# Gated cross-attention block: the probabilities of two batches transposed in 32x32 squares and exchanged through DRAM, one row operand moved to PSUM, loads and engine orders changed

## The chip, the cores and the metric

One Trainium2 chip, one core of it. The metric is the device time of one launch in microseconds (us); the kernel before takes 123.71 us (median of 3 runs, 123.65 to 123.78). TensorE (PE) does the matmuls, VectorE (DVE), ScalarE (ACT) and GpSimd (POOL) the work between them; SyncE (SP) issues nearly all DMAs.

## The reference, cut to what matters

`x` has 4 batches of 512 rows by 512 columns, `ctx` 4 batches of 512 by 256. Everything is float32.

```python
query  = einsum('bnc,dc->bnd', ctx, Wq) + bq
key    = einsum('bnc,dc->bnd', ctx, Wk) + bk
att    = softmax(einsum('bnd,bmd->bnm', query, key), axis=-1)
y      = einsum('bln,bmn->blm', layernorm(x), att)
x1     = x + tanh(g_xattn) * y
xn     = (x1 - mean(x1)) * rsqrt(var(x1) + eps) * ln_weight + ln_bias
f      = einsum('bsk,ok->bso', xn, sign(weight)) * max(abs(weight)) * gamma + beta
out    = x1 + tanh(g_ffn) * f
```

`y` contracts over the column of `att`. TensorE contracts over partitions, so `att`, which softmax leaves with its rows on partitions, has to be transposed before it is used.

## The kernel before, in words

A batch is four tiles `t` of 128 rows. Every operand of a matmul is held as a rounded part (`hi`, type fp32r) and a remainder (`lo`); a product is three matmuls (hi·hi, hi·lo, lo·hi), or two where the other side is exact (the signs of `weight`).

Per batch, on TensorE (function `back`, which runs a part of batch `b` and the front of batch `b + 1` together): `scores(b, t)` is 3 matmuls into `ps_score`; `turn_prob(b, t)` transposes a tile of probabilities, 4 matmuls of 128 columns by the identity; `attend(b, t)` is 12 matmuls of 512 columns into `ps_y`; `turn_ffn(b, t)` transposes the centred tile `zw`; `feed(b, t)` is 8 matmuls of 512 columns into `ps_ffn`.

Between them: DVE takes the row maximum (`row_max`), the reciprocal of the row sum (`invert`), the `lo` parts of the transposed tiles (`turned_prob_lo`, `turned_ffn_lo`), the residual add (`add_y`), the mean and the centred tile (`mean_x1`, `centre`), statistics of two tiles of `x` (`stats_x`) and the scaling of the second product (`scale_ffn`). ACT takes the exponentials (`exps`), their division (`normalise`), the `hi` parts, the squares and the other statistics. POOL takes the `lo` parts of the transposed `x` (`split_xt`), the two last adds (`add_shift`, `add_ffn`) and the powers. SP loads and stores.

The order on each engine is written out by hand, one list per engine (L480 to L530 for TensorE, L627 for ACT, L794 for DVE, L1010 for POOL, L286 for SP), and semaphores join them. Engines take their instructions strictly in that order, SP its DMAs too. The probabilities of batches 1 to 3 go through TensorE like this:

```python
turn(prob_bank(b, t), prob[:, t, :], pt_ready)                      # TensorE, L425
nc.scalar.activation(pt_hi[:, :, t * P:(t + 1) * P], ...)           # ACT, L617
nc.vector.tensor_tensor(pt_lo[:, :, cols], ..., ALU.subtract)       # DVE, L771, reads PSUM
```

and the centred tile is made by DVE with both large operands in SBUF: `in0=x1_buf`, `in1=ln_w` (L764).

Of the kernel before, what the change touches and what calls it, by code (L numbers as in the profile page):

```python
# [5 lines left out]
def flamingo_block_kernel(nc, x, x_t, ctx_t, g_xattn, g_ffn, wq_t, bq, wk_t, bk,  # L6
# [17 lines left out]
    P = 128  # L24
# [9 lines left out]
    HALF = T // 2  # L34

    es = ExitStack()
    with es:
# [96 lines left out]
        rows_in = sem("rows_in")  # L134
        swap_in = sem("swap_in")
# [42 lines left out]
        prob_done = sem("prob_done")  # L178
        xt_hi_done = sem("xt_hi_done")
# [56 lines left out]
        def _(sp):  # L236
# [38 lines left out]
            for t in range(T):  # L275
                load_x(1, t)

# [15 lines left out]
            for b in range(1, B - 1):  # L293
                store(b - 1, 1)
                load_next(b, 0)
                store(b - 1, 2)
                load_next(b, 1)
                store(b - 1, T - 1)
                for t in range(2, T):
                    load_next(b, t)  # L300
                store(b, 0)
            for t in range(1, T):
                store(B - 2, t)
# [17 lines left out]
        def _(pe):  # L321
            def last_projection(terms, js):
# [4 lines left out]
                for n in terms:  # L327
                    if n == 2:
                        pe.wait_ge(ctx_lo_done, i + 1)
                    for j in js:  # L330
                        w_hi, w_lo = ((wq_hi, wq_lo), (wk_hi, wk_lo))[j]
                        for k in range(KC):
                            mm = pe.matmul(proj_bank[B - 1][j][:, :], (w_hi, w_lo, w_hi)[n][:, k, :],  # L333
                                           (ctx_hi, ctx_hi, ctx_lo)[n][:, i, k, :],
# [38 lines left out]
            def scores(b, t):  # L373
# [21 lines left out]
            def early_projections(b):  # L395
# [3 lines left out]
                for n in range(3):  # L399
                    if n == 2:  # L400
                        pe.wait_ge(ctx_lo_done, b)
                    for j, (w_hi, w_lo) in enumerate(((wq_hi, wq_lo), (wk_hi, wk_lo))):
                        for k in range(KC):
                            mm = pe.matmul(proj_bank[b][j][:, :], (w_hi, w_lo, w_hi)[n][:, k, :],  # L404
                                           (ctx_hi, ctx_hi, ctx_lo)[n][:, b - 1, k, :],
# [73 lines left out]
            def back(b):  # L479

                if is_first(b):
                    scores(b + 1, 0)
                attend(b, 1)
                if is_first(b):
                    sum_bias()
                scores(b + 1, 1)
# [22 lines left out]
                feed(b, 3)  # L509

            def last(b):
# [10 lines left out]
                t = T - 1  # L522
# [31 lines left out]
            for b in range(B - 1):  # L554
                back(b)
            last(B - 1)

        @block.scalar
        def _(act):
# [13 lines left out]
            def exps(b, t):  # L573
                act.wait_ge(max_done, T * b + t + 1)
# [46 lines left out]
            def turned_ffn_hi(b, t):  # L621
                act.wait_ge(zt_ready, T * b + t + 1)
# [504 lines left out]
```

## Time and profile before

| | |
|---|---|
| time, median of 3 runs | 123.71 us |
| profiled execution, span of its instructions | 121.7 us |
| PE busy | 117.5 us (97%) |
| DVE busy | 94.9 us (78%) |
| ACT busy | 85.8 us (71%) |
| POOL busy | 96.5 us (79%) |
| TensorE's granted clock | 9 (90% of full speed or more) in each of the 40 slices |
| DMA | 17.15 MB, mean 141 GB/s |

The profile shows one execution. Its span begins with the first instruction and ends with the last DMA; the time of a run is 2.0 us more than this span (123.71 less 121.7), which lies around it and which no view shows. Four batches pass one after another; the stretch from 45.9 to 70.9 us, and that from 70.9 to 95.9, are two such stages of 25.0 us.

### The profile page before, as it was taken

How to read it: one execution, taken by the hardware profiler on the slowest of the kernel's cores; microseconds unless marked ns; L12 is line 12 of the kernel's file. 1: busy time of each engine (PE TensorE's matmuls, PEld its weight loads, DVE VectorE, ACT ScalarE, POOL GpSimd, SP SyncE). 2: the span in 40 equal slices, each digit the busy share in tenths (PEclk: the TensorE clock that was granted, in tenths of full speed). 3: DMA queues.
4: the chain of work that ended last, by engine and by line, in shares of the span. 5: the costliest groups of instructions: out<-in, count | busy, mean ns of one | idle time of the engine just before them, and what ended most of it. 6: DMA issues, size and time to landing. Idle time of an engine off the chain costs nothing.

```text
span 121.7 us, 1899 instructions
## 1 busy us (share of the span) xinstructions
PE 117.5 (97%) x568; PEld 95.4 (78%) x568; DVE 94.9 (78%) x190; ACT 85.8 (71%) x183; POOL 96.5 (79%) x111
## 2 busy tenths in 40 slices
PE   7999999999999999999999999999999999999980
PEld 6478888888887988878889888878888888888870
DVE  0178989987996995699957992998859948988991
ACT  3454899999999979267998794469997972245200
POOL 2249999929079989999985999994748999999970
PEclk9999999999999999999999999999999999999999
DMA  3999699743562320027761302557000013220045
GB/s 104 338 337 342 195 404 370 257 143 107 137 187 108 96 76 5 3 104 270 270 218 32 140 5 86 169 176 240 18 0 5 5 57 115 86 86 0 0 153 192
DMA packets 10109, 17.15 MB, mean 141 GB/s; under 512 B 1522, under 2 KB 2036, under 8 KB 10100
## 3 DMA queue, kind: packets, MB, share of 16 engines
q1 hardware_dynamic: 9808, 16.78, 40.4%
q10 hardware_dynamic: 292, 0.26, 0.7%
q8 instruction: 4, 0.07, 0.2%
q14 instruction: 5, 0.04, 0.1%
HBM read 12.59 MB, written 4.19 MB: 138 GB/s over the span
## 4 chain that ended last, share of the span: by engine, by line
PE 96%; DVE 2%; issue 0%
PE ps_y L446 37%; PE ps_ffn L459 23%; PE ps_score L381 7%; PE ps_turn L413 6%; PE ps_score L413 3%; PE ps_score L536 3%; PE ps_y L413 3%; PE ps_ffn L348 2%; PE ps_turn L333 2%; PE ps_y L404 2%; PE ps_ffn L404 2%; PE ps_score L390 1%; PE ps_turn L381 1%; PE ps_y L528 1%; PE ps_ffn L475 1%; PE ps_ffn L357 1%
## 5 line engine op out<-in xcount | busy, mean ns | idle before, releaser
L951 POOL TENSOR_TENSOR xt_lo<-xt_raw,xt_hi 128x512 fp32r<-128x512 f32 x16 | 22.0, 1380 | 5.6 <-ACT xt_hi L587 3.2
L446 PE MATMUL ps_y<-pt_hi,xt_hi 128*128 128x512 f32 x64 | 18.0, 402 | 0.0
L446 PE MATMUL ps_y<-pt_hi,xt_lo 128*128 128x512 f32 x64 | 17.5, 395 | 0.0
L446 PE MATMUL ps_y<-pt_lo,xt_hi 128*128 128x512 f32 x64 | 17.5, 395 | 0.0
L459 PE MATMUL ps_ffn<-w_sign,zt_hi 128*128 128x512 f32 x60 | 17.2, 408 | 0.0
L459 PE MATMUL ps_ffn<-w_sign,zt_lo 128*128 128x512 f32 x60 | 16.5, 396 | 0.0
L575 ACT ACTIVATE prob<-ps_score,neg_max 128x512 f32<-128x512 f32 x14 | 9.5, 681 | 9.9 <-DVE neg_max L723 9.9
L446 PEld LDWEIGHTS ps_y<-pt_hi,xt_lo 128*128 128x128 f32 x64 | 12.0, 188 | 2.9
L446 PEld LDWEIGHTS ps_y<-pt_lo,xt_hi 128*128 128x128 f32 x64 | 12.0, 188 | 2.9
L790 DVE SCALAR_TENSOR_TENSOR ffn<-ps_ffn,rstd,gain 128x512 f32<-128x512 f32 x14 | 10.4, 745 | 4.6 <-PE ps_ffn L459 3.1
L446 PEld LDWEIGHTS ps_y<-pt_hi,xt_hi 128*128 128x128 f32 x64 | 11.7, 188 | 2.4
L459 PEld LDWEIGHTS ps_ffn<-w_sign,zt_lo 128*128 128x128 f32 x60 | 11.3, 188 | 2.8
L623 ACT ACTIVATE zt_hi<-ps_turn 128x512 fp32r<-128x512 f32 x16 | 9.5, 593 | 4.9 <-PE ps_turn L413 4.7
L963 POOL TENSOR_TENSOR x<-x,shift 128x512 f32<-128x512 f32 x8 | 10.3, 1292 | 2.3 <-ACT unread L606 2.2
L776 DVE TENSOR_TENSOR zt_lo<-ps_turn,zt_hi 128x512 fp32r<-128x512 f32 x16 | 10.9, 682 | 1.5 <-ACT zt_hi L623 1.3
L459 PEld LDWEIGHTS ps_ffn<-w_sign,zt_hi 128*128 128x128 f32 x60 | 10.6, 189 | 1.9
L764 DVE SCALAR_TENSOR_TENSOR zw<-ctx_sb,neg_mean,ln_w 128x512 f32<-128x512 f32 x8 | 11.3, 1408 | 0.2
L968 POOL TENSOR_TENSOR x<-x,ffn 128x512 f32<-128x512 f32 x8 | 11.3, 1412 | 0.0
L581 ACT ACTIVATE prob<-prob,row_inv 128x512 f32<-128x512 f32 x16 | 11.0, 716 | 0.0
L963 POOL TENSOR_TENSOR ctx_sb<-ctx_sb,shift 128x512 f32<-128x512 f32 x8 | 10.3, 1291 | 0.0
L723 DVE TENSOR_REDUCE neg_max<-ps_score 128x1 f32<-128x512 f32 x14 | 9.5, 682 | 1.0 <-PE ps_score L381 0.7
L606 ACT ACTIVATE unread<-ctx_sb,neg_mean 128x512 f32<-128x512 f32 x8 | 5.8, 724 | 5.8 <-DVE neg_mean L759 5.8
(192 smaller groups left out, 273.3 us busy)
## 6 DMA issues: line engine op xcount, KB each, us to landing
xt_raw<-in_x_t_dram SPq DMA_DIRECT2D x16, 256.0 KB, 2.9
ctx_sb<-in_ctx_t_dram SPq DMA_DIRECT2D x8, 256.0 KB, 5.1
x_sb<-in_x_dram SPq DMA_DIRECT2D x8, 256.0 KB, 4.6
ctx_sb<-in_x_dram SPq DMA_DIRECT2D x8, 256.0 KB, 5.7
out_dram<-x SPq DMA_DIRECT2D x8, 256.0 KB, 2.0
out_dram<-ctx_sb SPq DMA_DIRECT2D x7, 256.0 KB, 2.0
w_raw<-in_weight_t_dram SPq DMA_DIRECT2D x4, 256.0 KB, 6.9
ln_w<-in_ln_weight_dram SPq DMA_DIRECT2D x1, 256.0 KB, 5.8
```

The source lines that it names most:

```text
L381: mm = pe.matmul(score_bank(b, t)[:, :], lhs[:, b, t * P:(t + 1) * P], rhs[:, b, :], start=(i == 0), stop=(i == 2))
L413: mm = pe.transpose(bank[:, k * P:(k + 1) * P], src[:, k * P:(k + 1) * P], ident[:, :])
L446: mm = pe.matmul(ps_y[t % 2][:, :], lhs[:, t, k, :], rhs[:, k, :], start=(k == 0 and i == 0), stop=(k == KN - 1 and i == 2))
L459: mm = pe.matmul(ps_ffn[(t + 1) % 2][:, :], lhs[:, t % 2, k, :], w_sign[:, k, :], start=(k == 0 and i == 0), stop=(k == KN - 1 and i == 1))
L575: nc.scalar.activation(prob[:, t, :], score_bank(b, t)[:, :], ACT.Exp, bias=neg_max[:, t:t + 1], accum_out=row_sum[:, t:t + 1])\
L581: nc.scalar.activation(prob[:, t, :], prob[:, t, :], ACT.Copy, scale=row_inv[:, t:t + 1]).then_inc(prob_done, 1)
L764: nc.vector.scalar_tensor_tensor(out=zw[:, t, :], in0=x1_buf[b % 2][:, t, :], scalar=neg_mean2[:, t:t + 1], in1=ln_w[:, :], op0=ALU.add, o ...
L776: nc.vector.tensor_tensor(zt_lo[:, t % 2, :, :], ps_turn[t % 2][:, :].rearrange("p (k m) -> p k m", k=KN), zt_hi[:, t % 2, :, :].bitcast(f ...
L790: nc.vector.scalar_tensor_tensor(out=ffn[:, t, :], in0=ps_ffn[(t + 1) % 2][:, :], scalar=rstd2[:, t:t + 1], in1=gain[:, :], op0=ALU.mult, ...
L951: nc.gpsimd.tensor_tensor(xt_lo[:, t, :, :], xt_raw[:, t, :, :], xt_hi[:, t, :, :].bitcast(f32), ALU.subtract).then_inc(xt_lo_done, 1)
L963: nc.gpsimd.tensor_tensor(x1_buf[b % 2][:, t, :], x1_buf[b % 2][:, t, :], shift[:, :], ALU.add).then_inc(x1b_done, 1)
L968: nc.gpsimd.tensor_tensor(x1_buf[b % 2][:, t, :], x1_buf[b % 2][:, t, :], ffn[:, t, :], ALU.add)\
```

## The change

For batches 2 and 3 the transposition of the probabilities leaves TensorE. DVE transposes each tile in 32x32 squares (`square_blocks`, one instruction a tile, SBUF to SBUF into the space of `w_raw`); SP writes the squares of a pair of tiles to DRAM with four DMAs of 32 partitions each (`swap_write`), and reads them back with one DMA, so that the squares are on the right partitions (`swap_read`); ACT and DVE make the `hi` and `lo` parts from SBUF for a whole pair (`exchanged_prob_hi`, `exchanged_prob_lo`). So that what comes back lies well, the query rows of these batches are taken in another order in the projection (`in_pairs`), and the first attended tile of each of these batches is computed in two halves (`attend_in_pairs`), whose operand and result are four runs of 64 columns. `ln_w` is copied to the bank `ps_turn[1]` once, and `centre` reads it there; the transposes of `zw` then use `ps_turn[0]` (some `ps_score`). At the start `gates` and `lnb_col` are loaded ahead of most of `ctx`, and the transposed `x` ahead of `x`. All engines' lists are written anew, with a list of their own (`back_exchange`) for the stages that prepare batches 2 and 3.

```diff
@@ loads at the start
             load_ctx(0)
             sp.dma_start(wq_sb[:, :, :], ...)
-            load_ctx(1)
-            for b in range(2, B):
-                load_ctx(b)
-            for t in range(T):
-                load_x(0, t)
             sp.dma_start(gates[:, 0:1], ...)
             sp.dma_start(gates[:, 1:2], ...)
+            load_ctx(1)
             sp.dma_start(lnb_col[:, :], ln_bias_t[:, :]).then_inc(gates_in, 16)
+            for b in range(2, B):
+                load_ctx(b)
             for t in range(T):
                 load_xt(0, t)
+            for t in range(T):
+                load_x(0, t)
@@ SP
+            def swap_write(b, h):
+                i = b - FIRST_SWAP
+                sp.wait_ge(blocks_done, T * i + HALF * (h + 1))
+                for a in range(A):
+                    sp.dma_start(swap[i, h, :, :, a, :, :].rearrange("c i k m -> i c k m"),
+                                 blocks[a * SQ:(a + 1) * SQ, h, :, :, :]).then_inc(swap_out[i][h], 16)
+            def swap_read(b, h):
+                i = b - FIRST_SWAP
+                sp.wait_ge(swap_out[i][h], 16 * A)
+                if i > 0:
+                    sp.wait_ge(pt_lo_done, pair_count(b - 1, h))
+                sp.dma_start(pt_raw[:, h, :, :, :].rearrange("p a k m -> p (a k m)"),
+                             swap[i, h].rearrange("c i a k m -> (c i) (a k m)")).then_inc(swap_back[i][h], 16)
@@ TensorE
+            def attend_in_pairs(b):
+                ...
+                for h in range(2):
+                    pe.wait_ge(pt_hi_done, pair_count(b, h))
+                    for i, (lhs, rhs) in enumerate(((xt_hi, pt_hi), (xt_lo, pt_hi), (xt_hi, pt_lo))):
+                        if i == 2:
+                            pe.wait_ge(pt_lo_done, pair_count(b, h))
+                        for k in range(KN):
+                            mm = pe.matmul(pair_columns(ps_y[0][:, :], h), lhs[:, 0, k, :],
+                                           pair_columns(rhs[:, k, :], h), ...)
+            def back_exchange(b):
+                scores(b + 1, 2)
+                attend(b, 1)
+                scores(b + 1, 3)
+                turn_ffn(b, 0)
+                attend(b, 2)
+                turn_ffn(b, 1)
+                attend(b, 3)
+                feed(b, 0)
+                if b + 2 < B:
+                    scores(b + 2, 0)
+                turn_ffn(b, 2)
+                feed(b, 1)
+                turn_ffn(b, 3)
+                feed(b, 2)
+                feed(b, 3)
+                attend_in_pairs(b + 1)
+                ...
@@ ACT
             nc.scalar.activation(w_sign[:, :, :], w_raw[:, :, :], ACT.Sign)...
+            act.wait_ge(ln_w_in, 16)
+            act.wait_ge(proj_lo, 8)
+            nc.scalar.activation(ps_turn[1][:, :], ln_w[:, :], ACT.Copy).then_inc(ln_w_moved, 1)
+            def exchanged_prob_hi(b, h):
+                act.wait_ge(swap_back[b - FIRST_SWAP][h], 16)
+                act.wait_ge(y_ready, T * b)
+                nc.scalar.activation(pt_hi..., pt_raw[:, h, :, :, :]..., ACT.Copy)...
@@ DVE
             def centre(b, t):
...
-                                               in1=ln_w[:, :], op0=ALU.add, op1=ALU.mult)\
+                                               in1=ps_turn[1][:, :], op0=ALU.add, op1=ALU.mult)\
+            def square_blocks(b, t):
+                dve.wait_ge(prob_done, T * b + t + 1)
+                if b > FIRST_SWAP:
+                    dve.wait_ge(swap_out[b - 1 - FIRST_SWAP][t // HALF], 16 * A)
+                ...
+                nc.vector.transpose(squares[:, :, :, t % HALF, :],
+                                    prob[:, t, :].rearrange("p (k c i) -> p k c i", k=KN, c=A)).then_inc(blocks_done, 1)
+            def exchanged_prob_lo(b, h):
+                dve.wait_ge(pt_hi_done, pair_count(b, h))
+                ...
+                nc.vector.tensor_tensor(columns[0], pt_raw[:, h, :, :, :]..., columns[1].bitcast(f32), ALU.subtract)...
```

TensorE, the end of the stage that prepares batch 2, before: `ident,prob` rows are the transposes of probabilities, `ident,zw` those of the centred tile, `w_sign` rows are `feed`, `ps_y<-pt` rows `attend`.

```order
L413 MATMUL ps_turn<-ident,zw 128x128 x4
L413 MATMUL ps_score<-ident,prob 128x128 x8
L413 MATMUL ps_y<-ident,prob 128x128 x4
L459 MATMUL ps_ffn<-w_sign,zt_hi 128x512 x4
L459 MATMUL ps_ffn<-w_sign,zt_lo 128x512 x4
L413 MATMUL ps_y<-ident,prob 128x128 x4
```

The same place in the program of after, from the transpose of the last centred tile to the first attended tile of batch 2.

```order
L489 MATMUL ps_turn<-ident,zw 128x128 x4
L556 MATMUL ps_ffn<-w_sign,zt_hi 128x512 x4
L556 MATMUL ps_ffn<-w_sign,zt_lo 128x512 x4
L556 MATMUL ps_ffn<-w_sign,zt_hi 128x512 x4
L556 MATMUL ps_ffn<-w_sign,zt_lo 128x512 x4
L524 MATMUL ps_y<-pt_hi,xt_hi 128x4x64 x4
L524 MATMUL ps_y<-pt_hi,xt_lo 128x4x64 x4
L524 MATMUL ps_y<-pt_lo,xt_hi 128x4x64 x4
```

The 16 transposes of probabilities are gone, the first attended tile stands behind all four `feed`s, and its matmuls are 256 columns in four runs (the second half, three more such rows, follows).

DVE, in the same stage of after, from the last row maximum of batch 2 (`neg_max`) on; `w_raw<-prob` are the squares, `zt_lo` the remainder of a transposed centred tile.

```order
L893 TENSOR_REDUCE neg_max<-ps_score 128x1
L929 TENSOR_SCALAR neg_mean<-sum 128x1
L934 SCALAR_TENSOR_TENSOR zw<-ctx_sb,neg_mean,ps_turn 128x512
L962 TENSOR_TENSOR zt_lo<-ps_turn,zt_hi 128x512
L944 STREAM_TRANSPOSE w_raw<-prob 128x4x4x32
L898 RECIPROCAL row_inv<-row_sum 128x1
L944 STREAM_TRANSPOSE w_raw<-prob 128x4x4x32 x2
L922 SCALAR_TENSOR_TENSOR ctx_sb,sum<-ps_y,y_scale,ctx_sb 128x512
L962 TENSOR_TENSOR zt_lo<-ps_turn,zt_hi 128x512
```

The squares stand in the middle of the stage, where before the remainders of the probabilities stood at its end; the residual add (`ctx_sb,sum`) and the next `zt_lo` are behind the last two. At the end of the stage DVE's list of after goes on like this (`ctx_hi` is the space that the read from DRAM fills):

```order
L893 TENSOR_REDUCE neg_max<-ps_score 128x1
L962 TENSOR_TENSOR zt_lo<-ps_turn,zt_hi 128x512
L951 TENSOR_TENSOR pt_lo<-ctx_hi,pt_hi 128x16x64 x2
L976 SCALAR_TENSOR_TENSOR ffn<-ps_ffn,rstd,gain 128x512 x2
L922 SCALAR_TENSOR_TENSOR x,sum<-ps_y,y_scale,x_sb 128x512
```

The two remainders of the pairs, from SBUF and 1024 elements each, stand between the last `zt_lo` of batch 1 and its last two scalings.

SP, the first exchange in the list of after, with the loads and stores around it:

```order
L281 DMA out_dram<-x 128x512
L313 DMA prob_swap<-w_raw 32x4x256 x8
L322 DMA ctx_hi<-prob_swap 128x1024 x2
L277 DMA ctx_sb<-in_x_dram 128x512
L274 DMA xt_raw<-in_x_t_dram 128x512
L281 DMA out_dram<-x 128x512
```

Eight writes and two reads are put into SP's list; the loads of two tiles for later batches and the last store of batch 0 stand behind them.

## Rows read from the trace of the kernel before

**Rows 1.** Page, part 1: busy time, share of the span, instructions.
```profile
PE 117.5 (97%) x568; PEld 95.4 (78%) x568; DVE 94.9 (78%) x190; ACT 85.8 (71%) x183; POOL 96.5 (79%) x111
```
**Rows 2.** Waits, TensorE's only row: total us, times, longest.
```profile
PE ps_score L536 <- PEq L1116: 0.8, 1, 0.8
```
**Rows 3.** Chain that ended last, in order of time: start us, us, what.
```profile
14.43 2.79 PE ps_ffn L404 x12
...
29.72 0.44 PE ps_turn L413 x4
...
59.87 1.87 PE ps_ffn L459 x8
61.73 2.79 PE ps_y L446 x12
64.53 0.44 PE ps_turn L413 x4
64.97 0.87 PE ps_score L413 x8
65.84 0.44 PE ps_y L413 x4
...
70.90 0.69 PE ps_score L381 x3
...
116.36 0.95 PE ps_y L528 x8
```
**Rows 4.** Windows, one stage: length, busy PE, PEld, DVE, ACT, POOL, clock, DMA.
```profile
70.90:95.90 25.00, 25.00 (x126) 20.44 (x125) 19.80 (x41) 19.67 (x45) 19.89 (x24) 1.00 0.26 85
```
**Rows 5.** DVE's groups by shape: busy us, mean ns, idle before.
```profile
L790 DVE SCALAR_TENSOR_TENSOR ffn<-ps_ffn,rstd,gain 128x512 f32<-128x512 f32 x14 | 10.4, 745 | 4.6 <-PE ps_ffn L459 3.1 <-POOL rstd L1007 1.5
L723 DVE TENSOR_REDUCE neg_max<-ps_score 128x1 f32<-128x512 f32 x14 | 9.5, 682 | 1.0 <-PE ps_score L381 0.7 <-PE ps_score L390 0.3
L771 DVE TENSOR_TENSOR pt_lo<-ps_score,pt_hi 128x512 fp32r<-128x512 f32 x8 | 5.4, 682 | 0.0
L742 DVE BATCH_NORM_STATS2 st<-x_sb 128x6 f32<-128x512 f32 x6 | 4.1, 682 | 0.0
...
L905 DVE TENSOR_TENSOR wk_lo<-wk_sb,wk_hi 128x256 fp32r<-128x256 f32 x1 | 0.4, 420 | 0.0
```
**Rows 6.** DVE's timeline, centred tiles of batch 2: start us, us, what.
```profile
77.75 1.81 DVE L764 SCALAR_TENSOR_TENSOR zw<-x,neg_mean,ln_w 128x512 f32<-128x512 f32 x1
...
80.99 1.51 DVE L764 SCALAR_TENSOR_TENSOR zw<-x,neg_mean,ln_w 128x512 f32<-128x512 f32 x1
...
87.54 0.73 DVE L764 SCALAR_TENSOR_TENSOR zw<-x,neg_mean,ln_w 128x512 f32<-128x512 f32 x1
```
**Rows 7.** POOL's timeline, at 12, 78 and 79 us.
```profile
12.31 2.40 POOL L956 TENSOR_TENSOR ctx_lo<-ctx_sb,ctx_hi 128x1024 fp32r<-128x1024 f32 x1
...
77.71 1.30 POOL L968 TENSOR_TENSOR ctx_sb<-ctx_sb,ffn 128x512 f32<-128x512 f32 x1
78.96 1.75 POOL L951 TENSOR_TENSOR xt_lo<-xt_raw,xt_hi 128x512 fp32r<-128x512 f32 x1
```
**Rows 8.** ACT's groups by shape.
```profile
L581 ACT ACTIVATE prob<-prob,row_inv 128x512 f32<-128x512 f32 x16 | 11.0, 716 | 0.0
...
L587 ACT ACTIVATE xt_hi<-xt_raw 128x512 fp32r<-128x512 f32 x12 | 7.1, 619 | 0.0
```
**Rows 9.** ACT's timeline, at 25 us.
```profile
24.95 1.91 ACT L700 ACTIVATE w_sign<-w_raw 128x2048 fp32r<-128x2048 f32 x1
```
**Rows 10.** Page, part 6, DMA issues: count, KB each, median us from issue to landing.
```profile
xt_raw<-in_x_t_dram SPq DMA_DIRECT2D x16, 256.0 KB, 2.9
...
x_sb<-in_x_dram SPq DMA_DIRECT2D x8, 256.0 KB, 4.6
```
**Rows 11.** DMA issues, answer by line: median us to landing.
```profile
h_swap<-shift_h SPq DMA_DIRECT2D x2, 128.0 KB, 2.3
```
**Rows 12.** SP's timeline: two issues of the exchange at 30 us.
```profile
30.53 1.17 SPq L289 DMA_DIRECT2D h_swap<-shift_h  x2
```

More of the change, by code:

```diff
@@ L178, in flamingo_block_kernel @@
         prob_done = sem("prob_done")
+        blocks_done = sem("blocks_done")
+        swap_out = [[sem(f"swap_out{b}_{h}") for h in range(2)] for b in range(FIRST_SWAP, B)]
+        swap_back = [[sem(f"swap_back{b}_{h}") for h in range(2)] for b in range(FIRST_SWAP, B)]
         xt_hi_done = sem("xt_hi_done")
@@ L292, in _ @@
             store(0, 0)
[L293 to L303, printed above, removed]
+            load_next(1, 0)
+            store(0, 1)
+            load_next(1, 1)
+            store(0, 2)
+            swap_write(2, 0)
+            swap_write(2, 1)
+            swap_read(2, 0)
+            swap_read(2, 1)
+            load_next(1, 2)
+            store(0, 3)
+            load_next(1, 3)
+            store(1, 0)
+            load_next(2, 0)
+            load_next(2, 1)
+            store(1, 1)
+            load_next(2, 2)
+            store(1, 2)
+            store(1, 3)
+            swap_write(3, 0)
+            swap_write(3, 1)
+            swap_read(3, 0)
+            swap_read(3, 1)
+            store(2, 0)
+            load_next(2, 3)
+            store(2, 1)
+            store(2, 2)
+            store(2, 3)
             store(B - 1, 0)
@@ L321, in _, with in_pairs @@
         def _(pe):
+            def in_pairs(tile, outer):
+                return tile.rearrange(f"p ({outer} j) -> p t a j", t=T, a=A)
             def last_projection(terms, js):
@@ L332, in last_projection @@
                         for k in range(KC):
[L333 to L334 removed]
+                            bank = proj_bank[B - 1][j][:, :]
+                            rows = (ctx_hi, ctx_hi, ctx_lo)[n][:, i, k, :]
+                            mm = pe.matmul(in_pairs(bank, "t a") if j == 0 else bank, (w_hi, w_lo, w_hi)[n][:, k, :],
+                                           in_pairs(rows, "a t") if j == 0 else rows,
                                            start=(n == 0 and k == 0), stop=(n == 2 and k == KC - 1))
@@ L403, in early_projections @@
                         for k in range(KC):
-                            mm = pe.matmul(proj_bank[b][j][:, :], (w_hi, w_lo, w_hi)[n][:, k, :],
-                                           (ctx_hi, ctx_hi, ctx_lo)[n][:, b - 1, k, :],
+                            bank = proj_bank[b][j][:, :]
+                            rows = (ctx_hi, ctx_hi, ctx_lo)[n][:, b - 1, k, :]
+                            paired = j == 0 and b >= FIRST_SWAP
+                            mm = pe.matmul(in_pairs(bank, "t a") if paired else bank, (w_hi, w_lo, w_hi)[n][:, k, :],
+                                           in_pairs(rows, "a t") if paired else rows,
                                            start=(n == 0 and k == 0), stop=(n == 2 and k == KC - 1))
@@ L482, in back @@
                     scores(b + 1, 0)
+                scores(b + 1, 1)
                 attend(b, 1)
@@ L553, in _ @@
             attend(0, 0)
-            for b in range(B - 1):
+            for b in range(FIRST_SWAP - 1):
                 back(b)
+            for b in range(FIRST_SWAP - 1, B - 1):
+                back_exchange(b)
             last(B - 1)
@@ L704, in _ @@
                 nc.scalar.activation(xt_hi[:, t, :, :], xt_raw[:, t, :, :], ACT.Copy).then_inc(xt_hi_done, 1)
-            for b in range(B - 1):
+            for b in range(FIRST_SWAP - 1):
                 back(b)
+            for b in range(FIRST_SWAP - 1, B - 1):
+                back_exchange(b)
             square_x1(B - 1, 0)
@@ L940, in _ @@
             mean_x1(0, 0)
-            dve.wait_ge(rows_in, 48)
+            dve.wait_ge(ln_w_moved, 1)
             centre(0, 0)
-            for b in range(B - 1):
+            for b in range(FIRST_SWAP - 1):
                 back(b)
+            for b in range(FIRST_SWAP - 1, B - 1):
+                back_exchange(b)
             last(B - 1)
@@ L1081, in _ @@
             pool.wait_ge(shift_done, 4)
-            for b in range(B - 1):
+            for b in range(FIRST_SWAP - 1):
                 back(b)
+            for b in range(FIRST_SWAP - 1, B - 1):
+                back_exchange(b)
             last(B - 1)
```

225 lines of the change are left out of this document (183 added, 42 removed).

## Prediction

> **What bounds the kernel now.** I read the page's busy shares first [rows 1]: PE 97%, the others 71 to 79%. Then the waits [rows 2]: PE has one row, 0.8 us at the very start, so nothing later makes it wait. The chain in order of time [rows 3] says the same: piece after piece of PE, each starting where the last ended (64.53 + 0.44 is 64.97). The window of one stage [rows 4] closes it: PE busy 25.00 of 25.00 us, its granted clock 1.00 (2.4 GHz), DVE 19.80, ACT 19.67, POOL 19.89. So a microsecond taken from PE's list is a microsecond of the kernel, as long as nobody else becomes late; and a wait newly put in front of PE is lost in full. The sum is made against the profiled execution, span 121.7 us, plus the 2.0 that lie around it, 123.7, which is the median too.
>
> **What PE loses and gains.** Before, one batch's probabilities cost 8 transposes in 0.87 us and twice 4 in 0.44 (the pieces at 64.97 and 65.84, and a second like the latter behind a feed [rows 3]), 1.75 us. Two batches: 3.50 us go. Added: the first attended tile of each, 12 matmuls of 512 columns in 2.79 us (the piece at 61.73 [rows 3]), becomes 24 of 256. The last product of the kernel already runs 256 columns, each with its own weights, 8 in 0.95 us (at 116.36 [rows 3]), 0.119 us each, so 24 take 2.85: +0.06, twice +0.12. Scores, feeds and other turns are only moved. PE's list is 3.38 us shorter; with no wait anywhere, 123.71 - 3.38 = 120.33. The runs of 64 columns (32 in the projections) have no row; at worst such a matmul costs what one of 512 does (0.233 us), at best nothing; I take nothing, since the bytes are the same.
>
> **What DVE gets.** Gone: four remainders of probabilities per stage, 0.68 each (L771 [rows 5]), 2.73. Added: four square transposes. No row shows one; it handles 512 elements, SBUF to SBUF. The nearest row is the one-input statistics from SBUF, 0.68 (L742 [rows 5]); below, a pass of two elements at once could make it about 0.4; above, twice a pass, 1.36. I take 0.68: 2.73. Added: two remainders of 1024 elements with both inputs in SBUF. 256 such take 0.42 (L905 [rows 5]), 512 elements 0.68, so 0.26 per 256 more: 1.21 each, 2.42 for two.
>
> The centred tiles show what two SBUF inputs cost beside POOL: 0.73 us when alone, 1.81 and 1.51 when POOL's instructions run beside them [rows 6], and POOL's instruction next to one is 1.75 where another is 1.30 [rows 7]. By the Trainium skill's page "SBUF — State Buffer", section "Who interferes with whom", the port pair that DVE and GpSimd share is an exclusive lock, which a DVE instruction with two SBUF inputs takes against a GpSimd one that reads SBUF; the 1.81 against 0.73 agrees. It speaks for one half of this change and against the other. With `ln_w` in PSUM the tile should cost what the like instruction from PSUM does, 0.75 (L790 [rows 5]): 1.81 + 1.51 - 2 x 0.75 = 1.8 us less in this stage. The pair remainders now have two SBUF inputs, and each may take 1.08 more (1.81 - 0.73).
>
> DVE per stage: 19.80 - 2.73 - 1.83 + 2.73 + 2.42 = 20.4 us, with both extra waits 22.6. PE's stage is 25.00 - 1.75 + 0.06 = 23.3. So DVE has room, but its spare goes from 5.2 us to 2.9, at worst 0.7.
>
> **ACT and POOL.** ACT's copies of the pairs: 512 take 0.62 (L587 [rows 8]) and 2048 take 1.91 [rows 9], so 1024 take about 1.05, two 2.1, for four smaller ones of about 0.62: nothing added. POOL gets no work. The copy of `ln_w` (0.62) stands behind `w_sign`, which ends at 26.86 [rows 9]: 27.5, centred by 28.2; PE turns that tile at 29.72 [rows 3], and the scores moved ahead of it only change places with those behind. Cost 0, cover 1.5 us; but DVE's list of batch 0 stands behind this wait, up to 1.91 + 0.62 = 2.5 us late. The loads: `gates` and `lnb_col` are three small issues ahead of `ctx`; an issue is about 0.6 us (two in 1.17 [rows 12]), so later `ctx` comes up to 1.8 us later. POOL's remainder of batch 2 ends at 12.31 + 2.40 = 14.71 [rows 7]; PE wants it two thirds into the 2.79 us from 14.43, at 16.29 [rows 3]. Cover 1.6: cost 0 taken, 0.2 at worst.
>
> **The exchange.** From the end of the last scores of the stage PE has: three `turn`s and one more (4 x 0.44), two attends (2 x 2.79), four feeds (4 x 1.87), in the first exchange one scores (0.69) [rows 3] = 15.5 us, then the first half (1.43) before it needs the second pair: 16.9 us for batch 2, 16.2 for batch 3. In that time: row maximum 0.68 [rows 5], exponential 0.72, a square 0.72, two divisions 1.43 (L581 [rows 8], taken for all passes of that shape), the last square transpose 0.68: 4.2. Then SP: the first four writes are out, the last four issue in 4 x 0.58 [rows 12] = 2.3; they land in 2.3 like the exchange of 128 KB in the profile [rows 11], at worst 4.6 like the loads at the start [rows 10]. The read, 0.58 to issue, moves 512 KB: between one 256 KB load, 2.9 [rows 10], and twice that, 5.8; I take 4.4, the middle, since part of a load's time does not grow with it. ACT's copy 1.05. Sum 14.9 us (13.4 to 18.6). It is there 2.0 us early for batch 2, 1.3 early for batch 3: hidden. On SP it stands ahead of the loads of two `x` tiles and one store, whose users come a stage later. If ACT has to wait for the read, the copies of `x_t`, the biases and the next exponential behind it in its list wait too, so the cover once gone costs PE one for one.
>
> **What I add.** Nothing that I can point to stops PE, but every list is new, DVE's spare is halved and the remainders of the pairs stand at the end of its stage, right ahead of PE's use. I take 0.5 us in all, between nothing and about 1.2 (one extra lock of 1.08 that reaches PE): 120.8.
>
> **The rivals.**
> - *The first batches stall.* Batches 0 and 1 have no exchange, yet their order is new and had no wait to lose. For: DVE up to 2.5 us late behind `ln_w` in batch 0. Against: 1.5 us of cover at the first turn. Half of the 2.5 reaching PE is 1.25: 121.6.
> - *The exchange comes late.* With writes landing in 4.6 and the read in 4.4 to 5.8 the chain is 17.2 to 18.6, in the middle 17.9: late by 1.0 and 1.7. 120.3 + 2.7 = 123.0. For: eight issues and two landings in series, each read behind all eight writes on SP. Against: the DMA share of the second stage is 0.26 [rows 4], so the start's 4.6 is a crowded number.
> - *DVE becomes the bound* (the other side). Place: the two stages with squares. Transposes at 1.36 add 2.7, two locks 2.2, so DVE needs 25.3 in a stage of 23.3: 2.0 each, 120.3 + 4.0 = 124.3, slower. It decides against the change from 25.0 us of DVE in a stage, 1.7 above PE's. For: the lock is in the trace. Against: it takes both bounds at once; one alone stays at 23.1 or 22.6.
> - *Matmuls with four runs are slow.* At 0.233 instead of 0.119, 24 cost 2.7 more, two batches 5.5: 125.8, slower; it decides from 0.07 us more per matmul. For: no row has such a result. Against: runs of 64 are long. The Trainium skill, "SBUF — State Buffer", section "Door 1: The DMA port swizzle", holds that PSUM's lines are 8 bytes and that any non-contiguous PSUM pattern slows matmuls significantly; by it this would be the case, if whole lines inside a run did not save it, and no run here shows that yet.
>
> **Chances.** Forecast (120.2 to 121.6) 0.54; first batches 0.15; exchange late 0.13, of it 0.08 faster, 0.03 the same, 0.02 slower; DVE 0.13, of it 0.03 the same, 0.10 slower; slow matmuls 0.05. Faster by over 0.2% (what this measurement can tell apart, 0.25 us): 0.54 + 0.15 + 0.08 = 0.77; within it 0.06; slower 0.02 + 0.10 + 0.05 = 0.17. The range, 120.0 to 123.4, leaves out the DVE and matmul cases and the late end of the exchange, a little under 2 in 10.
>
> **What would show it.** PE: about 114 us busy, no transposes of probabilities in batches 2 and 3, first attended tiles of these at 2.85 us, the waits list with under a microsecond in all; a PE row waiting on ACT `pt_hi` means the exchange, on DVE `pt_lo` or `zt_lo` the DVE case. DVE: squares at 0.68, centred tiles all near 0.75, pair remainders 1.2 to 2.3. DMA: writes landing in under 3 us, reads in under 5. Wrong would be: a PE wait of over 1 us ahead of a first attended tile, squares over 1.2, or 256-column matmuls further apart than 0.13.

## The result, and the profile after

The changed kernel takes 122.66 us (median of 20 runs, 121.83 to 122.97), the kernel before 123.24 in the same comparison (20 runs, 122.64 to 123.93): ratio 0.9942, 95% interval 0.9923 to 0.9962. That is faster by 0.6%, where 2.4% was forecast (120.8 against 123.71, which is 0.5 us above the median of these 20 runs). The profiled execution has a span of 121.1 us (121.7 before). Ratios leave out slow executions: four of the twelve of the kernel with `x` behind `x_t` below, at a granted clock of 0.986, and one of the twelve of the kernel with loads on ACT's queue; the medians count them.

The page of the changed kernel, busy times, against [rows 1]:

```profile
PE 115.1 (95%) x560; PEld 92.3 (76%) x560; DVE 91.0 (75%) x194; ACT 86.4 (71%) x180; POOL 94.7 (78%) x111
```

PE is 2.4 us less busy than before, and its share falls from 97 to 95%: it now waits. TensorE's waits of the changed kernel, against the single row of [rows 2] (total us, times, longest), and then the waits of DVE and POOL between 8 and 24 us:

```profile
PE ps_ffn L489 <- DVE q_lo L904: 0.9, 1, 0.9
PE ps_score L655 <- PEq L1366: 0.8, 1, 0.8
PE ps_ffn L417 <- DMA wk_sb<-in_wk_t_dram: 0.3, 1, 0.3
PE ps_score L454 <- ACT prob L698: 0.3, 1, 0.3
PE ps_ffn L480 <- POOL ctx_lo L1186: 0.3, 1, 0.3
```

```profile
POOL ctx_hi L1299 <- DMA ctx_sb<-in_ctx_t_dram: 3.7, 1, 3.7
DVE st L912 <- DMA x_sb<-in_x_dram: 3.2, 1, 3.2
```

Four of the five PE rows stand ahead of the first attended tile, and the one of 0.8 was there before the change. The chain that ended last, which in [rows 3] was PE piece after piece, runs in the changed kernel through the load of `x` and through an exchange (start us, us, what):

```profile
8.84 6.30 DMA x_sb<-in_x_dram
15.16 0.69 DVE st L912
...
20.05 0.63 PE ps_ffn L489 x4
...
63.68 2.62 DMA prob_swap<-w_raw
66.32 7.12 DMA ctx_hi<-prob_swap
...
74.95 1.94 ACT x_sb L735 x3
```

DVE's statistics wait for `x`, which is now loaded behind `x_t`; the roundings `q_lo` stand behind them in DVE's list, and PE waits for these. At 66 us a read of the exchange takes 7.1 us, where the median of the four is 4.4.

A row of waits counts only the time in which PE shows no work at all; what a late operand costs is read from the starts of PE's pieces. Here are the product of batch 2 that needs POOL's remainder of `ctx`, and the transposes that come behind DVE's `q_lo`, first in the changed kernel and then in the kernel before:

```profile
15.26 0.63 PE L480 MATMUL ps_ffn<-ctx_hi,wk_lo 128*128 128x512 f32 x2
16.16 0.74 PE L480 MATMUL ps_ffn<-ctx_lo,wq_hi 128*128 128x512 f32 x2 [0.28 <-POOL ctx_lo L1186]
...
18.54 0.64 PE L402 MATMUL ps_turn<-ctx_hi,wq_lo 128*128 128x512 f32 x2
20.05 0.63 PE L489 MATMUL ps_ffn<-ident,prob 128*128 128x128 f32 x4 [0.87 <-DVE q_lo L904]
```

```profile
15.67 0.63 PE L404 MATMUL ps_ffn<-ctx_hi,wk_lo 128*128 128x512 f32 x2
16.13 0.63 PE L404 MATMUL ps_ffn<-ctx_lo,wq_hi 128*128 128x512 f32 x2
...
18.41 0.62 PE L333 MATMUL ps_turn<-ctx_hi,wq_lo 128*128 128x512 f32 x2
18.87 0.60 PE L413 MATMUL ps_ffn<-ident,prob 128*128 128x128 f32 x4
```

From start to start these take 0.90 us instead of 0.46, and 1.51 instead of 0.46. Added up in this way over all pieces from the first projection of batch 1 to the first attended tile, POOL's late remainders cost PE 0.8 us and DVE's late `q_lo` 1.1.

The cleanest reading is by two windows: from the first early projection of batch 1 to the first attended tile (the same 53 or so matmuls in both kernels), and from there to the end. Columns as in [rows 4]: window, length, busy PE, PEld, DVE, ACT, POOL, clock, DMA. The kernel before:

```profile
11.47:21.61 10.14, 10.14 (x53) 8.41 (x52) 8.96 (x21) 9.46 (x22) 9.65 (x9) 1.00 0.89 312
21.61:121.70 100.09, 96.63 (x482) 79.38 (x480) 81.10 (x159) 71.69 (x154) 81.66 (x92) 1.00 0.31 107
```

The changed kernel:

```profile
10.79:22.82 12.03, 10.88 (x53) 8.10 (x52) 8.51 (x21) 9.59 (x23) 11.62 (x9) 1.00 1.04 378
22.82:121.10 98.28, 94.48 (x474) 76.94 (x472) 77.74 (x163) 72.16 (x151) 79.97 (x93) 1.00 0.46 147
```

The second window is 1.81 us shorter. The first is 1.89 us longer, and eats that. What is left of the gain in these two executions is the 0.68 us by which the first window began earlier. I do not count that as an effect of the change: over the 14 profiles of this study the window began anywhere from 10.29 to 12.26 us, 10.29 to 11.83 without the one experiment that made it late, the same matmuls ahead of it. So these two profiles show what was gained and lost, but not the 0.6% of the medians.

### The profile page after: what moved, and what is told of

It reads as the page before. It is cut to its first block, busy times and chain, and to the rows that moved or that the text cites. A ratio compares the mean times of both kernels' runs of the same rounds, so it can differ in the third digit from the quotient of the medians.

```text
span 121.1 us, 1944 instructions
## 1 busy us (share of the span) xinstructions
PE 115.1 (95%) x560; PEld 92.3 (76%) x560; DVE 91.0 (75%) x194; ACT 86.4 (71%) x180; POOL 94.7 (78%) x111
## 4 chain that ended last, share of the span: by engine, by line
PE 63%; DMA 13%; SPq 9%; DVE 7%; ACT 2%; issue 2%; DVEq 1%; ACTq 0%
PE ps_y L543 28%; PE ps_ffn L556 17%; DMA ctx_hi<-prob_swap 6%; PE ps_score L454 5%; DMA x_sb<-in_x_dram 5%; PE ps_turn L489 3%; SPq L270 3%; SPq L313 2%; PE ps_y L524 2%; DMA prob_swap<-w_raw 2%; SPq L274 2%; PE ps_score L489 2%; ACT x_sb L735 2%; DVE st L912 2%; PE ps_turn L402 2%
## 5 line engine op out<-in xcount | busy, mean ns | idle before, releaser
L543 PE MATMUL ps_y<-pt_hi,xt_hi 128*128 128x512 f32 x56 | 15.8, 404 | 0.0
L543 PE MATMUL ps_y<-pt_hi,xt_lo 128*128 128x512 f32 x56 | 15.4, 396 | 0.0
L543 PE MATMUL ps_y<-pt_lo,xt_hi 128*128 128x512 f32 x56 | 15.3, 395 | 0.0
L543 PEld LDWEIGHTS ps_y<-pt_hi,xt_lo 128*128 128x128 f32 x56 | 10.5, 188 | 2.7 <-POOL xt_lo L1181 0.2
L543 PEld LDWEIGHTS ps_y<-pt_lo,xt_hi 128*128 128x128 f32 x56 | 10.5, 188 | 2.6
L748 ACT ACTIVATE zt_hi<-ps_turn 128x512 fp32r<-128x512 f32 x13 | 7.7, 595 | 6.6 <-PE ps_turn L489 6.5
L543 PEld LDWEIGHTS ps_y<-pt_hi,xt_hi 128*128 128x128 f32 x56 | 10.0, 188 | 1.9
L922 DVE SCALAR_TENSOR_TENSOR ctx_sb<-ps_y,y_scale,ctx_sb 128x512 f32<-128x512 f32 x8 | 6.0, 745 | 4.9 <-PE ps_y L543 4.4
L962 DVE TENSOR_TENSOR zt_lo<-ps_turn,zt_hi 128x512 fp32r<-128x512 f32 x13 | 8.9, 685 | 0.6 <-ACT zt_hi L748 0.6
L489 PE MATMUL ps_turn<-ident,zw 128*128 128x128 f32 x52 | 7.8, 273 | 0.0
```

Source lines behind the costliest of these rows:

```text
L489: mm = pe.transpose(bank[:, k * P:(k + 1) * P], src[:, k * P:(k + 1) * P], ident[:, :])
L543: mm = pe.matmul(ps_y[t % 2][:, :], lhs[:, t, k, :], rhs[:, k, :], start=(k == 0 and i == 0), stop=(k == KN - 1 and i == 2))
L748: nc.scalar.activation(zt_hi[:, t % 2, :, :], turn_bank(b, t)[:, :].rearrange("p (k m) -> p k m", k=KN), ACT.Copy)\
L962: nc.vector.tensor_tensor(zt_lo[:, t % 2, :, :], turn_bank(b, t)[:, :].rearrange("p (k m) -> p k m", k=KN), zt_hi[:, t % 2, :, :].bitcast( ...
```

## The experiments

Two theories. **Start:** the new order of the loads costs PE 1.5 to 1.9 us ahead of the first attended tile, and the forecast saving is there behind it. **Exchange:** the read that shares the DMA engines with what SP issues behind it costs PE 1.2 us. The rival to both: PE's saving is not there. All ratios are to the kernel before, with 95% intervals; the changed kernel's is 0.9942.

### The old load order

```diff
 load_ctx(0); wq
-gates x2; load_ctx(1); lnb_col; load_ctx(2), (3)
-load_xt(0, t) x4; load_x(0, t) x4
+load_ctx(1), (2), (3); load_x(0, t) x4
+gates x2; lnb_col; load_xt(0, t) x4
```

> The changed kernel, with the loads at the start issued in the order of the kernel before (ctx, then x, then gates and lnb, then xt). Theory: the new load order costs 1.9 us between the first early projection of batch 1 and the first attended tile (12.03 us there against 10.14 before), so this kernel is 1.5 to 1.9 us faster than the changed one: ratio to the kernel before about 0.980 (0.977 to 0.984) where the changed one had 0.994; DVE's first statistics wait for x less than 0.5 us (3.15), PE's waits for q_lo and ctx_lo go. Rival A: the start of the two profiles differs only by chance of the clock's level in the first 10 us, and the load order is free: ratio 0.992 to 0.996. Rival B: PE's own saving of 3.4 us is not there: ratio 0.992 to 0.996 although the waits go.

Measured: 120.43 us, ratio 0.9783 (0.9750 to 0.9816). Run again later:

> The changed kernel with the old load order once more, beside the next three on the same chip. 0.978 if the first result holds (0.975 to 0.982); the stretch from the first early projection to the first attended tile 10.1 to 10.9 us, depending on whether ACT's tanh has to wait for lnb.

120.89 us, 0.9814 (0.9766 to 0.9862). The windows of that second run:

```profile
10.95:21.11 10.16, 10.16 (x53) 8.42 (x52) 9.01 (x21) 9.49 (x23) 9.67 (x9) 1.00 0.92 304
21.11:119.10 97.99, 94.29 (x474) 77.09 (x472) 77.41 (x163) 72.14 (x151) 80.20 (x92) 0.99 0.49 154
```

The first window is what it was before the change (10.14), and the second 2.1 us shorter (2.5 in the first run: 97.62). The loads alone held back 1.6 to 2.0 us, and the kernel with the old order takes about the forecast's 120.8. In the first of the two runs the first window was 10.89 us, since ACT's tanh had to wait 1.2 us for `lnb_col`, which landed 8.2 us after its issue; in the second it took 7.2.

### The new load order on the kernel before

> The kernel before with only the loads at the start in the order of the changed kernel. Theory (the new order costs PE 1.5 to 1.9 us wherever it stands): stretch from the first early projection to the first attended tile 11.6 to 12.1 us instead of 10.14, ratio 1.012 to 1.016, and DVE waits about 3 us for x. Rival (the loss belongs to the changed lists of the engines and not to the loads): ratio 0.998 to 1.003.

Measured: 124.60 us, ratio 1.0119 (1.0087 to 1.0152). The waits of this run from 8 to 24 us, and its windows:

```profile
POOL ctx_hi L1051 <- DMA ctx_sb<-in_ctx_t_dram: 3.5, 1, 3.5
DVE st L742 <- DMA x_sb<-in_x_dram: 2.6, 1, 2.6
...
PE ps_ffn L413 <- DVE q_lo L734: 1.0, 1, 1.0
```

```profile
11.17:22.69 11.52, 10.48 (x54) 8.26 (x52) 8.51 (x21) 9.60 (x23) 11.04 (x10) 1.00 1.05 372
22.69:122.80 100.11, 96.63 (x482) 79.39 (x480) 81.15 (x159) 71.72 (x154) 81.68 (x92) 0.99 0.30 103
```

The first window grows by 1.38 us and the second not at all (100.11, 100.09). So the loads cost time whatever kernel stands behind them. By starts of PE's pieces 1.2 us of it is `q_lo`, and POOL's remainders are only 0.15, where they were 0.8 in the changed kernel. The ratio is at the lower end of the expected 1.012 to 1.016.

### Which of the loads

`x` behind `x_t`, gates and `lnb_col` late as before (the edit is shown against the old load order):

```diff
 load_ctx(0); wq; load_ctx(1), (2), (3)
-load_x(0, t) x4; gates x2; lnb_col; load_xt(0, t) x4
+load_xt(0, t) x4; load_x(0, t) x4; gates x2; lnb_col
```

> The changed kernel with gates and lnb behind x as in the kernel before, but x still behind xt. Theory (x behind xt does most of it, since DVE's statistics wait 3.15 us for x, and q_lo of the second projection stands behind them): DVE's wait shrinks only by the three issues, about 1.4 us, to some 1.7; POOL's ctx comes 1.4 us earlier, PE's waits for ctx_lo go; the time is 0.4 to 1.0 us above that of the old order, ratio about 0.985 to 0.989. Rival (gates and lnb ahead of ctx do it all): same time as with the old order, within 0.3 us.

Measured: 123.40 us, 0.9993 (0.9955 to 1.0030): no gain is left. My expectation missed, and so did the rival. DVE's wait for `x` did shrink, to 1.3 us, but the gates now land last, and ACT's tanh stands ahead of a rounding in ACT's list. ACT's timeline in this run:

```profile
18.95 0.20 ACT L852 ACTIVATE tanh_g<-gates 128x2 f32<-128x2 f32 x1 [2.68 <-DMA lnb_col<-in_ln_bias_t_dram]
```

DVE's `q_lo` waits 2.0 us for that rounding and PE 1.9 us for `q_lo`. The other half, gates first but `x` ahead of `x_t` (against the changed kernel):

```diff
 load_ctx(0); wq; gates x2; load_ctx(1); lnb_col; load_ctx(2), (3)
-load_xt(0, t) x4; load_x(0, t) x4
+load_x(0, t) x4; load_xt(0, t) x4
```

> The changed kernel with x ahead of xt again, but gates and lnb still ahead of ctx. Theory: DVE's wait for x falls from 3.15 to about 0.7 us (x is issued 2.4 us earlier), what is left is POOL's ctx, 1.4 us late, with PE waits for ctx_lo of 0.7 to 1.0 us: ratio about 0.985 to 0.989, so that this kernel and the one with x behind xt share the loss about evenly. Rival (x behind xt does it all): same time as with the old order, within 0.3 us. Rival (gates and lnb do it all): same time as the changed kernel, 0.994.

Measured: 121.62 us, 0.9874 (0.9839 to 0.9909), as expected. POOL waits 3.9 us for `ctx`; PE's row for `ctx_lo` has only 0.3 us, but by starts of its pieces the remainders cost PE 1.06 of the 1.08 us by which the first window (11.22) is longer than before. So the early gates alone cost about 1 us. The two moves do not add up. `x` behind `x_t` costs 0.7% where the gates are early (0.9874 to 0.9942) and about 2% where they are late; the gates first cost 0.6 to 0.9% by themselves and take back some of what the other move costs. Then all of `ctx`, gates and `lnb_col`, `x`, `x_t`:

> The changed kernel with all of ctx first, then gates and lnb, then x, then xt. With the old order the stretch from the first early projection of batch 1 to the first attended tile was 10.89 us, 0.75 above the kernel before, because ACT's tanh waited 1.2 us for lnb and q_lo and the turns behind it came late (PE 0.43); with gates and lnb ahead of ctx POOL was late instead. Theory (three separate deadlines: ctx for POOL first, gates for ACT's tanh, x for DVE's statistics): here ctx is on time, tanh does not wait, x is 1.4 us later but DVE waits under 1 us, which was harmless: stretch 10.1 to 10.5 us, time at or up to 0.5 us under that of the old order, ratio 0.974 to 0.979. Rival (x may not be any later than in the old order): ratio 0.982 to 0.987, DVE's wait for x 1 us or more and PE waiting on q_lo.

Measured: 120.88 us, 0.9812 (0.9774 to 0.9850). The first window is 10.16 us as expected and PE waits for nothing in it, but the ratio is above the expected 0.974 to 0.979 and cannot be told from the old order's. Last, the three small loads on ACT's queue and `x` ahead of `x_t` on SP's, together with the earlier exponential below:

> The same as the kernel with the earlier exponential, and gates and lnb are issued from ACT's queue behind the biases, so that ctx, x and xt follow each other on SP. Theory: all three deadlines are met (ctx for POOL, gates for tanh, x for DVE): stretch from the first early projection to the first attended tile 10.1 to 10.3 us, ratio 0.972 to 0.977. Rival (three issues on ACT's queue delay ACT's first roundings of wk and wq, and with them the first projection): the start of the early projections moves 0.5 us or more later, ratio 0.980.

Measured: 123.05 us, 0.9976 (0.9942 to 1.0010), worse than either case I had put down. SP's timeline in that run:

```profile
0.72 0.86 SPq L270 DMA_DIRECT2D ctx_sb<-in_ctx_t_dram  x2
1.64 0.42 SPq L284 DMA_DIRECT2D wq_sb<-in_wq_t_dram  x1
2.10 6.08 SPq L270 DMA_DIRECT2D ctx_sb<-in_ctx_t_dram  x6
8.23 2.09 SPq L277 DMA_DIRECT2D x_sb<-in_x_dram  x4
```

Six issues of `ctx` took 6.08 us, where they take 2.81 with the gates behind them on SP's queue. `ctx` of batch 1 was late, and PE waited 1.8 us for POOL's copy of it. That the loads on the second queue hold up SP's issues is inferred from this edit alone; no view shows how.

### The exchange

SP waits for the second read before it goes on:

```diff
 swap_read(2, 0)
 swap_read(2, 1)
+sp.wait_ge(swap_back[0][1], 16)
 load_next(1, 2)
```

> The changed kernel; SP waits until the second read of batch 2's exchange has landed before it issues the loads and the store behind it. Theory: the read took 7.1 us instead of 4.4 because it shared the DMA engines with the transfers issued right behind it; alone it takes 4.4 to 5, ACT's wait of 2.57 us ahead of the pair copy falls under 0.5, the attended tile of batch 2 is back to 2.9 us (3.35) and the scores behind come 0.7 us earlier: 1.0 to 1.3 us faster than the changed kernel, ratio about 0.985. Rival A: the read is slow by itself (its own pattern of pieces in DRAM): it still takes 7 us, the wait stays, ratio 0.994 or above. Rival B: the held-back loads become late in their turn (xt of batch 2, tiles 2 and 3, and x of batch 3): the wait moves to ACT or POOL on xt_raw, ratio 0.992 to 1.0.

Measured: 122.46 us, 0.9950 (0.9925 to 0.9974): no change. DMA issues of this run by tile, from issue to landing:

```profile
DMA to landing us min/median/max: 3.9/4.3/4.4
```

The read did get fast, and ACT's wait fell from 2.6 to 1.1 us. In the two profiles PE came from the first attended tile of batch 2 to the next in 4.72 us instead of 5.34, but this execution's start was 0.5 us slower (first window 12.52), and over the runs the 0.6 us do not show. Some wait of PE's scores stayed, as ACT's chain there now goes through POOL's biases for `x` (`ACT x_sb L736 <- POOL y_bias L1228: 2.0, 1, 2.0` among the waits), behind which the same exponential stands. Part of the rival that held-back loads are late came true too (ACT waited 0.6 us for `x_t`). Then the exchange left out, on the old load order, so that the pairs hold unsorted squares:

```diff
-swap_write(2, h); swap_read(2, h); the same for batch 3
-act.wait_ge(swap_back[b - FIRST_SWAP][h], 16)
+act.wait_ge(blocks_done, T * (b - FIRST_SWAP) + HALF * (h + 1))
-... pt_raw[:, h, :, :, :] ...
+... blocks[:, h, :, :, :] ...
```

> The changed kernel with the old load order and without the exchange through DRAM: ACT and DVE read the squares where the transposes left them (no exchange takes place, so the pairs hold the squares unsorted; 16 writes and 4 reads are left out). Theory now: once the start is mended the exchange is all but hidden, the waits of 1.8 and 0.7 us on ACT cost PE 0.25 us at most: ratio 0.974 to 0.979 against 0.978 with the exchange. Rival (the theory of the trace of the changed kernel, that the late read costs 1.2 us): ratio 0.966 to 0.970.

Measured: 121.14 us, 0.9820 (0.9788 to 0.9853), no faster than with the exchange (0.9783, 0.9814). Neither the expected ratio nor the rival's came, but the exchange theory falls as an explanation of the missing 2%. What remains of the cost is an occasional one. First attended tiles of the exchanged batches last 2.87 to 2.88 us undisturbed; one of the two lasted 3.36 in the changed kernel, 3.42 and 3.61 in two other profiles. Last, the exponential behind which PE's scores waited:

```diff
 exchanged_prob_hi(b + 1, 0)
+if b + 2 < B: exps(b + 2, 0)
 exchanged_prob_hi(b + 1, 1)
 split_xt(b + 1, 1); bias_x(b + 1, (0,)); bias_x(b + 1, (1,)); bias_x(b + 1, (2,))
-if b + 2 < B: exps(b + 2, 0)
```

> The changed kernel with the old load order, and ACT takes the first exponential of batch 3 ahead of its copy of the second pair, not behind that copy, a split and three biases. Theory: what the exchange still costs is that scores (3,1) start 0.24 us late behind that exponential (score pieces 1.73 to 1.88 us instead of 1.39); here the piece takes 1.4: 0.3 us faster than with the old order alone, ratio about 0.975; the wait for the read on ACT shrinks from 1.8 to about 1.1 us. Rival (the copy of the second pair becomes late instead): PE waits in the attended tile of batch 2, ratio 0.98 or above.

Measured: 121.17 us, 0.9837 (0.9786 to 0.9887): no gain. The wait of the scores is gone, as expected (PE's only row of waits left is that at the very start), and their piece takes 1.40 us instead of 1.73; in the time that is too small to be seen. The ratio is the rival's, but its place is not: the attended tile of batch 2 lasts 2.88 us.

### The transposes' price, and `ln_w` in PSUM

On the kernel before, three quarters of the transposes of batches 2 and 3 left out:

```diff
-def turn(bank, src, ready):
-    for k in range(KN):
+def turn(bank, src, ready, n=KN):
+    for k in range(n):
...
-    turn(prob_bank(b, t), prob[:, t, :], pt_ready)
+    turn(prob_bank(b, t), prob[:, t, :], pt_ready, KN if b < 2 else 1)
```

> The kernel before, with only the first 128 columns of each probability tile of batches 2 and 3 transposed (24 of their 32 transposes left out), nothing else changed. By the prediction's price (1.75 us for 16 as the chain shows them, 0.109 each) it is 2.6 us faster, ratio 0.979. By starts of the pieces on PE, where a set of four lasts 0.35 and the first matmul of the next piece of another shape is 0.09 longer, a transpose alone is worth 0.088: 2.1 us, ratio 0.983. Rival (another engine takes over as soon as PE gets shorter): ratio 0.988 or above.

Measured: 122.08 us, 0.9919 (0.9885 to 0.9952). Only 1.0 us came by the ratio (1.3 by the medians), from 24 transposes: the rival's case. TensorE's waits and PE's timeline in that run:

```profile
PE ps_ffn L459 <- DVE ffn L790: 1.2, 2, 0.6
```

```profile
66.42 0.27 PE L413 MATMUL ps_y<-ident,prob 128*128 128x128 f32 x1
67.25 0.94 PE L459 MATMUL ps_ffn<-w_sign,zt_hi 128*128 128x512 f32 x3 [0.56 <-DVE ffn L790]
```

PE's busy time behind the first attended tile falls from 96.63 to 94.47, so 24 transposes are worth 2.16 us, 0.090 each: the price by starts of pieces (2.1) holds, the prediction's 2.6 does not. And half of it is lost at once, since the next feed wants a bank from which DVE has not yet read: with the transposes went the pause that hid DVE. In the changed kernel no such row is among PE's waits; that its new order of scores, feeds and turns keeps the wait away is argued, and no run isolates it.

Last, on the old load order, the centred tiles read `ln_w` from SBUF again:

```diff
-in1=ps_turn[1][:, :], op0=ALU.add, op1=ALU.mult)
+in1=ln_w[:, :], op0=ALU.add, op1=ALU.mult)
```

> The changed kernel with the old load order, and the centred tiles read ln_w from SBUF again instead of PSUM. By the prediction's step: without the PSUM operand some centred tiles beside POOL's instructions last 1.5 to 1.8 us again instead of 0.74, DVE's stage grows by up to 1.8 us; its spare against PE is 2.9 us, so PE loses 0 to 0.5 us: ratio 0.978 to 0.982. Rival (DVE is closer to the bound than its busy share shows, since the transposes of zt and the feeds behind them wait for the centred tiles): 1 us or more lost, ratio 0.986 or above.

Measured: 125.28 us, 1.0158 (1.0105 to 1.0212), slower than the kernel before; the rival's case and more. DVE's groups by shape in the changed kernel, and then in this run (busy us, mean ns, idle before):

```profile
L934 DVE SCALAR_TENSOR_TENSOR zw<-x,neg_mean,ps_turn 128x512 f32<-128x512 f32 x8 | 5.9, 742 | 1.4 <-ACT ps_turn L868 1.3
L934 DVE SCALAR_TENSOR_TENSOR zw<-ctx_sb,neg_mean,ps_turn 128x512 f32<-128x512 f32 x8 | 5.8, 741 | 0.1
L944 DVE STREAM_TRANSPOSE w_raw<-prob 128x512 f32<-128x512 f32 x8 | 5.5, 702 | 1.3 <-ACT prob L704 1.3
L951 DVE TENSOR_TENSOR pt_lo<-ctx_hi,pt_hi 128x1024 fp32r<-128x1024 f32 x4 | 4.9, 1220 | 1.7 <-ACT pt_hi L790 1.7
```

```profile
L934 DVE SCALAR_TENSOR_TENSOR zw<-ctx_sb,neg_mean,ln_w 128x512 f32<-128x512 f32 x8 | 9.7, 1226 | 0.1
L934 DVE SCALAR_TENSOR_TENSOR zw<-x,neg_mean,ln_w 128x512 f32<-128x512 f32 x8 | 8.8, 1097 | 1.7 <-ACT ps_turn L868 1.7
```

16 centred tiles cost 18.5 us instead of 11.7. POOL pays as well, and so does PE; the second window of this run:

```profile
20.82:122.30 101.48, 95.07 (x474) 76.63 (x472) 83.62 (x163) 72.64 (x151) 85.86 (x93) 0.99 0.47 148
```

Against 97.99 us of the old-order run: 3.5 us longer, DVE 6.2 and POOL 5.7 us busier. PE's waits there are short and many (0.7, 0.4 and 0.3 us on DVE's `zw` and `zt_lo`). So the small-looking edit carries the others: without it the other edits, on the old load order, are worth less than nothing.

## Why the prediction was right or wrong

**The failed step is the load order**, in the part on ACT and POOL: "Cover 1.6: cost 0 taken, 0.2 at worst". It costs 1.38 us by the window on the kernel before, 1.3 to 1.5 by the medians and the ratio there, and 1.6 to 2.0 in the changed kernel (0.9942 against 0.9814 and 0.9783). Two things were wrong in it. I had weighed `ctx`, that is POOL's remainder, and there the cover did not hold: by starts of PE's pieces it cost 0.8 us in the changed kernel, 1.06 with the gates alone early and 0.15 on the kernel before. The remainder of batch 2 in the changed kernel:

```profile
13.72 2.39 POOL L1186 TENSOR_TENSOR ctx_lo<-ctx_sb,ctx_hi 128x1024 fp32r<-128x1024 f32 x1
```

It ends at 16.11 us, 1.4 later than before, inside the 1.8 that I had allowed. But PE's projections began at 10.79 us and not at 11.47, so of the cover of 1.6 read from one execution about 0.9 was left. And I had not priced `x` behind `x_t` at all, though the diff shows it in the same lines: four issues later on SP, in front of DVE's statistics, with the roundings for PE queued behind these; that cost PE 1.1 to 1.6 us where the gates were early. Rows for it were at hand, since the page of before has `x` landing 4.6 us after its issue [rows 10]. A row of before without a wait (DVE's statistics started at once) had said nothing on how much later it could start.

**PE's saving was over-sized.** 3.38 was taken; between 2.1 and 2.7 us came (second window's PE busy 96.63, and 93.90 to 94.48 with the changed lists and `ln_w` in PSUM). The chain's pieces [rows 3] put to each set of four transposes the 0.09 us by which the first matmul of another shape behind it starts late. By the cut-down kernel a transpose is worth 0.090, not 0.109, so 32 are 2.9 and not 3.5. That kernel keeps one transpose of each set and so the switch; that the switch remains where the whole set goes is argued, as other pieces follow each other, but the largest saving agrees (2.73 + 0.16 is 2.9). The pairs' first tiles cost about 0.08 more each than one of 512 columns (2.88, 2.79 to 2.82), 0.16 for the forecast's 0.12.

**The 0.5 us for small stalls** hid this. Behind the start, the second window with the old loads is 2.1 to 2.5 us shorter and PE's work 2.3 to 2.5, so stalls took only 0.1 to 0.2; what the 0.5 paid for was the over-sized saving. That the sum came near, 2.9 forecast and 2.2 to 2.8 measured with the loads as before, is luck.

**The exchange** was sized right as a typical case, and its tail was not. Writes 2.5 us (2.3 forecast), reads 4.4 in the median as taken; the chain is hidden to within half a microsecond. But a read landed anywhere from 3.5 to 7.1 us after its issue, and the 5.8 at the upper end did not hold. The rival "exchange late" had the right place, and in single executions 0.5 to 1.1 us of its price of 2.7.

**DVE** went by its steps: squares 0.70 (0.68 forecast), remainders 1.22 (1.21), centred tiles 0.74 (0.75), pair copies on ACT 1.06 (1.05). The pair remainders, with two SBUF inputs, did not get slower; POOL's instruction beside one did, as its timeline in the changed kernel shows:

```profile
71.97 1.17 POOL L1225 TENSOR_TENSOR y_bias<-neg_mean,y_scale 128x2 f32<-128x2 f32 x1
...
75.12 1.81 POOL L1181 TENSOR_TENSOR xt_lo<-xt_raw,xt_hi 128x512 fp32r<-128x512 f32 x1 [0.77 <-ACT xt_hi L710]
```

A small bias instruction takes 1.17 and a remainder 1.81, where its group has 1.33 in the mean; DVE's pair remainders run from 71.87 to 73.09 us and from 74.56 to 75.79, so each time POOL's instruction starts second. The Trainium skill, "SBUF — State Buffer", section "Who interferes with whom", calls the port pair that the two engines share an exclusive lock; the trace agrees in that the one that comes second pays, and in the run with `ln_w` in SBUF both engines' groups get slower. What I had missed is the other half of it: I booked the relief as DVE's spare alone, and in the changed lists it was worth some 4 us (125.28 against 120.43 and 120.89).

**The rivals.** "The first batches stall" had the loss at the right end of the kernel, but not its cause, and its price of 1.25 us is less than the 1.6 to 2.0 that the loads cost: batch 0's wait on `ln_w` is there (1.3 us on DVE), and no row of PE's waits stands behind it. "DVE the bound" is the kernel with `ln_w` in SBUF, 125.3. "Slow matmuls" is out: 24 of four runs of 64 columns last 2.88 us, 0.12 each, like the plain ones of 256 columns (8 in 0.95 us [rows 3]). The Trainium skill, "SBUF — State Buffer", section "Door 1: The DMA port swizzle", says that any non-contiguous PSUM access pattern significantly slows down matmuls; at runs of 64 columns the trace does not agree.

## What to carry to other kernels

Price a moved load by the whole list behind its first reader, each load of a reordered group by itself: a wait that the trace of before does not show may be a microsecond away, and a cover read from one execution shrinks when the engine that it covers starts earlier in the next. A piece of PE work is worth the difference in starts with and without it, less the wait that it hid for another engine. And where two engines slow each other down on operands in SBUF, as DVE and POOL do here, moving one operand to PSUM relieves both, which the busy share of the one does not tell.

## What was not expected of the hardware

- The first two fp32 matmuls on `ctx` took 1.12 us in one execution and 2.08 in another, with the granted clock shown as 1.00 in both, and no view shows the cause. Where they took 1.16 us the first projection of batch 1 began at 10.29 us, where they took 2.07 to 2.08 at 11.25 to 11.83, so much of the spread of a kernel's runs (about 1 us) can come from there.
- With three loads of 0.5 to 2 KB moved to ACT's queue, six of SP's issues took more than twice as long (6.08 us for 2.81, one profile).
- Reads of 512 KB landed after 3.5 to 7.1 us; in the run in which SP waited for the first pair of them before it went on, after 3.9 to 4.4.
